# Last mixture computed densely, and the recurrence's reciprocal deviation moved to GpSimd

## The edit

In the recurrence the variance of each pair of tiles is kept per token in a tile of 128 x 2; GpSimd takes its reciprocal root by a first guess on the bits and three Newton steps, and PE widens it to all channels. Widening, normalising and the gate products move from slots 5 to 8 to slots 10 to 13, and the recurrence runs 142 slots behind. In the last stage each group of 512 tokens passes through all eight experts; VectorE adds the outputs with a share that is zero for the experts that were not chosen. Scatter, gather and combine go.

```diff
-    SHIFT = 9
+    SHIFT = 14
+    RSQRT_GUESS = 0x5F3759DF
+    NEWTON = 3
...
+            def inverse_std(pair):
+                n = count(OPS * pair + 1)
+                pool.wait_ge(s_var_sb, START + pair + 1)
+                pool.wait_ge(s_wide, START + pair)
+                pool.tensor_scalar(half_var[:, :], var[:, :], -0.5, None, ALU.mult).then_inc(s_newton, 1)
+                pool.tensor_scalar(rstd[:, :].bitcast(I32), var[:, :].bitcast(I32), -0.5, float(RSQRT_GUESS), ALU.mult, ALU.add).then_inc(s_newton, 1)
+                next(n)
+                for k in range(NEWTON):
+                    pool.wait_ge(s_newton, START + next(n))
+                    pool.tensor_tensor(part[:, :], rstd[:, :], rstd[:, :], ALU.mult).then_inc(s_newton, 1)
+                    pool.wait_ge(s_newton, START + next(n))
+                    pool.tensor_tensor(part[:, :], part[:, :], half_var[:, :], ALU.mult).then_inc(s_newton, 1)
+                    pool.wait_ge(s_newton, START + next(n))
+                    pool.tensor_scalar(part[:, :], part[:, :], 1.5, None, ALU.add).then_inc(s_newton, 1)
+                    pool.wait_ge(s_newton, START + next(n))
+                    pool.tensor_tensor(rstd[:, :], rstd[:, :], part[:, :], ALU.mult).then_inc(s_newton if k < NEWTON - 1 else s_rstd, 1)
...
+                        if g == 2 and b % 2 == 0 and j + b:
+                            inverse_std((IMG * j + b) // 2 - 1)
...
-                pe.matmul(var_at, core.mean_w[:, :], sq[:, :, :].rearrange("c b t -> c (b t)"), start=True, stop=True).then_inc(s_var, 1)
+                for b in range(2):
+                    mm = pe.matmul(var_at[:, b:b + 1], sq[:, b, :], core.mean_w[:, 0:1], start=True, stop=True)
+                mm.then_inc(s_var, 1)
+
+            def widen(pair):
+                pe.wait_ge(s_rstd, START + pair + 1)
+                for b in range(2):
+                    mm = pe.matmul(wide_at[:, b * TILE:(b + 1) * TILE], rstd[:, b:b + 1].broadcast_to([TILE, C]), core.ident[:, :], start=True, stop=True)
+                mm.then_inc(s_wide, 1)
...
-                    if s == 7:
+                    if s == 10:
+                        widen(q // 2)
+                    if s == 12:
                         gate(q // 2, 0, CG)
                         gate(q // 2, 1, 0)
-                    if s == 8:
+                    if s == 13:
...
+                act.activation(cent[:, b % 2, :], cent_at[:, b % 2 * TILE:(b % 2 + 1) * TILE], ACT.Identity, bias=b_cent[:, 0:1])
                 act.activation(sq[:, b % 2, :], cent_at[:, b % 2 * TILE:(b % 2 + 1) * TILE], ACT.Square, bias=b_cent[:, 0:1]).then_inc(s_sq, 1)
-
-            def inverse_std(pair):
-                flat = rstd[:, :, :].rearrange("c b t -> c (b t)")
-                act.preload_act_table_set(LOG_EXP)
-                act.wait_ge(s_var, START + pair + 1)
-                act.activation(flat, var_at, ACT.Ln, bias=core.norm.eps[1e-5][:, 0:1]).then_inc(s_ln, 1)
-                act.wait_ge(s_ln, START + pair + 1)
-                act.activation(flat, flat, ACT.Exp, scale=-0.5).then_inc(s_rstd, 1)
-                act.preload_act_table_set(SIG_TANH)
...
-                dve.wait_ge(s_rstd, START + pair + 1)
-                dve.scalar_tensor_tensor(out=v[:, :, :].rearrange("c b t -> c (b t)"), in0=cent_at, scalar=b_cent[:, 0:1],
-                                         in1=rstd[:, :, :].rearrange("c b t -> c (b t)"), op0=ALU.add, op1=ALU.mult).then_inc(s_v, 1)
+                dve.wait_ge(s_wide, START + pair + 1)
+                dve.tensor_tensor(v[:, :, :].rearrange("c b t -> c (b t)"), cent[:, :, :].rearrange("c b t -> c (b t)"), wide_at, ALU.mult).then_inc(s_v, 1)
+
+            def keep_variance(pair):
+                dve.wait_ge(s_var, START + pair + 1)
+                dve.wait_ge(s_rstd, START + pair)
+                dve.tensor_scalar(var[:, :], var_at, 1e-5, None, ALU.add).then_inc(s_var_sb, 1)
...
+    T, J = TOK // TILE, HALF // TILE
+    GROUPS, PER = T // J, TILE // E
+    SLOTS = GROUPS * E
...
-                ex.constants(pool)
-                ex.scatter_gpsimd(pool)
-                ex.combine_gpsimd(pool)
+                pool.memset(b2[:, :, :], 0.0).then_inc(s_const, 1)
+                for e in range(E):
+                    pool.memset(order[:, e:e + 1], float(E - e)).then_inc(s_const, 1)
...
+                def shift(b):
+                    if b == IMG // 2:
+                        pe.wait_ge(s_w, START + 16 * NPAR)
+                        for e in range(E):
+                            for c in range(K):
+                                at = e * K + c
+                                mm = pe.matmul(core.bank[5][:, at:at + 1], w1[:, e * HID + c * C:e * HID + (c + 1) * C], gain[:, 1, e:e + 1], start=True, stop=True)
+                        mm.then_inc(s_shift, 1)
...
+                def first(n, c):
+                    g, e = divmod(n, E)
+                    if n:
+                        pe.wait_ge(s_hid, START + K * (n - 1) + c + 1)
+                    pe.matmul(pre[c][:, :], w1[:, e * HID + c * C:e * HID + (c + 1) * C], u[:, g * HALF:(g + 1) * HALF], start=True, stop=True).then_inc(s_pre, 1)
...
+                def second(n, j):
+                    e = n % E
+                    if j == 0:
+                        if n >= 2:
+                            pe.wait_ge(s_acc, START + J * (n - 1))
+                        pe.wait_ge(s_hid, START + K * (n + 1))
                     for c in range(K):
-                        at = e * K + c
-                        mm = pe.matmul(core.bank[5][:, at:at + 1], w1[:, e * HID + c * C:e * HID + (c + 1) * C], gain[:, 1, e:e + 1], start=True, stop=True)
-                mm.then_inc(s_shift, 1)
-                ex.choose_tensor(pe)
-
-                def first(r):
-
+                        mm = pe.matmul(outs[n % 2][:, j * C:(j + 1) * C], hid[n % 3][:, c, j * TILE:(j + 1) * TILE], w2[:, e * HID + c * C:e * HID + (c + 1) * C],
+                                       start=(c == 0), stop=(c == K - 1))
+                    if j == J - 1:
+                        mm.then_inc(s_y, 1)
...
+                def residual(g):
+                    if g >= 2:
+                        pe.wait_ge(s_out, START + g - 1)
+                    for j in range(J):
+                        t = g * J + j
+                        pe.matmul(sums[g % 2][:, j * C:(j + 1) * C], X[:, t * TILE:(t + 1) * TILE], core.ident[:, :], start=True, stop=False)
+                        mm = pe.matmul(sums[g % 2][:, j * C:(j + 1) * C], share_t[:, t // PER, :], b2[:, t % PER, :], start=False, stop=True)
+                    mm.then_inc(s_x, 1)
...
+                for n in range(SLOTS + 2):
+                    if n == 5:
+                        pe.wait_ge(s_share, START + 1)
+                        for k in range(T // PER):
+                            mm = pe.transpose(sums[1][:, k * TILE:(k + 1) * TILE], share[:, k * TILE:(k + 1) * TILE], core.ident[:, :])
+                        mm.then_inc(s_turn, 1)
+                    if n % E == 0 and n:
+                        if n == E:
+                            pe.wait_ge(s_share_t, START + 1)
+                            pe.wait_ge(s_b2, START + 16 * PER)
+                        residual(n // E - 1)
                     for c in range(K):
-                        mm = pe.matmul(pre[r][:, c * TILE:(c + 1) * TILE], ex.w1[r][:, c * C:(c + 1) * C], ex.xt[r][:, :], start=True, stop=True)
-                    return mm
-
-                def second(r, expert):
-
-                    for c in range(K):
-                        mm = pe.matmul(outs[r][:, 0:C], hid[r][:, c * TILE:(c + 1) * TILE], w2[:, bass.ds(expert * HID + c * C, C)],
-                                       start=(c == 0), stop=(c == K - 1))
-                    return mm
-
-                ex.blocks_tensor(pe, first, second)
-                ex.combine_tensor(pe)
+                        if n < SLOTS:
+                            first(n, c)
+                        if n >= 2:
+                            second(n - 2, c)
...
+                act.wait_ge(s_step, START + 2)
+                act.activation(share[:, :], share[:, :], ACT.Exp).then_inc(s_exp, 1)
                 act.preload_act_table(ACT.Gelu)
-                act.wait_ge(s_shift, START + 1)
-                for e in range(E):
-                    of = slice(e * HID, (e + 1) * HID)
-                    act.activation(w1[:, of], w1[:, of], ACT.Copy, scale=gain[:, 0, e:e + 1]).then_inc(s_scaled, 1)
-                ex.scatter_scalar(act)
-                act.wait_ge(s_scaled, START + E)
-
-                def copy_w1(r, expert):
-                    return act.activation(ex.w1[r][:, :], w1[:, bass.ds(expert * HID, HID)], ACT.Copy)
-
-                def activated(n, r, expert):
-                    act.wait_ge(ex.s_o, START + lag(n))
+                act.wait_ge(s_shift, START + 2)
+                for n in range(SLOTS):
+                    e = n % E
```

(185 more changed lines are left out.)

26 lines of the change are left out of this document (13 added, 13 removed).

## The computation

```python
def _ln_t(v, eps=1e-05):
    m = jnp.mean(v, axis=-1, keepdims=True)
    s = jnp.var(v, axis=-1, keepdims=True)
    return (v - m) / jnp.sqrt(s + eps)
```

```python
logits = xt @ Wr + br
probs = jax.nn.softmax(logits, axis=-1)
top_p, top_idx = jax.lax.top_k(probs, TOP_K)
weights = top_p / top_p.sum(axis=-1, keepdims=True)
...
xe = xn[None, :, :] * ln_g[:, None, :] + ln_b[:, None, :]
h = jax.nn.gelu(jnp.einsum('end,edh->enh', xe, W1) + b1[:, None, :], approximate=False)
y = jnp.einsum('enh,ehd->end', h, W2) + b2[:, None, :]
...
out = (weights[:, :, None] * sel).sum(axis=1)
```

## The kernel as it stood

| | |
|---|---|
| device time, median of 3 runs | 5942.21 us (5939.36 to 5943.2) |
| the profiled execution's own time | 5942.8 us, span 5940.3 us, granted PE clock 0.872 |
| busy share: PE, PEld, DVE, ACT, POOL | 79%, 67%, 55%, 45%, 43% |
| DMA | 445.35 MB, mean 75 GB/s |

### Profiler output for the unedited kernel

How to read it: one execution, slowest core, us unless ns; L and a number is a source line. 1 busy time by engine, 2 the same in 40 slices (tenths; PEclk the granted TensorE clock), 3 DMA queues, 4 the chain that set the end, 5 groups by cost and what they waited for, 6 DMA issues and landing times. The chain is left out here.

```text
span 5940.3 us, 122279 instructions
## 1 busy us (share of the span) xinstructions
PE 4702.7 (79%) x45770; PEld 4004.7 (67%) x45770; DVE 3277.8 (55%) x8799; ACT 2702.5 (45%) x6650; POOL 2580.7 (43%) x2967
## 2 busy tenths in 40 slices
PE   5666659999999999999999998787334369585596
PEld 3333359999999999999999988332331269333595
DVE  2554557766666666666666633666896435114121
ACT  2333335555555555555555522343323246224585
POOL 1433448666666666665556600001331264301644
PEclk9555579999999999999999999998767689798798
DMA  1111134333333333333333200000000334112232
GB/s 42 62 44 49 61 115 147 119 116 100 114 100 114 102 114 100 114 107 110 99 114 106 89 2 2 4 0 2 0 0 14 114 105 113 33 46 59 89 101 73
DMA packets 290128, 445.35 MB, mean 75 GB/s; under 512 B 41348, under 2 KB 186886, under 8 KB 281350
## 3 DMA queue, kind: packets, MB, share of 16 engines
q1 hardware_dynamic: 273158, 403.95, 21.1%
q0 software_dynamic: 16384, 33.59, 1.9%
HBM read 340.06 MB, written 97.39 MB: 74 GB/s over the span
## 5 line engine op out<-in xcount | busy, mean ns | idle before, releaser
L896 PE MATMUL bank<-dg_table,dg_one_hot 128*128 128x144 bf16 x27648 | 1906.7, 228 | 12.7 <-ACT dg_one_hot L1005 10.5
L896 PEld LDWEIGHTS bank<-dg_table,dg_one_hot 128*128 128x128 bf16 x27648 | 1831.2, 101 | 32.1 <-issue 14.3
L1077 DVE TENSOR_TENSOR dg_products<-bank,dg_weight 128x432 f32<-128x432 f32 x1536 | 916.3, 600 | 54.2 <-POOL dg_folded L843 33.2
L834 POOL TENSOR_TENSOR dg_products<-dg_products 128x576 f32<-128x576 f32 x512 | 719.4, 1405 | 386.4 <-DVE dg_products L1077 202.1
L837 POOL TENSOR_TENSOR dg_products<-dg_products 128x288 f32<-128x288 f32 x512 | 406.7, 794 | 506.7 <-DVE dg_one_hot L1063 506.2
L1047 DVE TENSOR_TENSOR bank<-bank,dg_gate_c 128x8 f32<-128x8 f32 x1024 | 177.3, 173 | 791.6 <-ACT bank L969 784.5
L1000 ACT ACTIVATE dg_cell_distance<-dg_index,dg_minus_cell 128x1152 bf16<-128x1152 bf16 x384 | 478.4, 1246 | 20.5 <-DMA dg_index<-cell_index 20.3
L971 ACT ACTIVATE dg_tanh_cell<-bank 128x8 f32<-128x8 f32 x1024 | 181.3, 177 | 651.0 <-DVE bank L1050 651.0
L1005 ACT ACTIVATE dg_one_hot<-dg_cell_distance 128x1152 bf16<-128x1152 bf16 x384 | 444.9, 1159 | 50.6 <-PE bank L896 49.7
L876 PE MATMUL bank<-dg_hidden,dg_v_w 128*128 128x8 f32 x2048 | 355.7, 246 | 76.5 <-DVE dg_hidden L1055 66.9
L876 PEld LDWEIGHTS bank<-dg_hidden,dg_v_w 128*128 128x128 f32 x2048 | 316.4, 192 | 131.1 <-DVE dg_hidden L1055 124.9
(11 more groups left out here) (425 smaller groups left out, 8501.3 us busy)
## 6 DMA issues: line engine op xcount, KB each, us to landing
dg_index<-cell_index SPq DMA_DIRECT2D x512, 288.0 KB, 3.3
dg_table<-window_table SPq DMA_DIRECT2D x64, 1728.0 KB, 9.0
tap_weight<-df_weight SPq DMA_DIRECT2D x16, 1296.0 KB, 4.8
dg_weight<-tap_weight SPq DMA_DIRECT2D x64, 324.0 KB, 9.4
window_table<-df_windows SPq DMA_DIRECT2D x16, 864.0 KB, 3.5
ex_slot_inputs<-ex_slots_in SPq DMA_DIRECT2D x40, 256.0 KB, 3.7
ex_slots_in<-ex_slot_inputs SPq DMA_DIRECT2D x40, 256.0 KB
ex_slot_outputs<-ex_slots_out SPq DMA_DIRECT2D x40, 256.0 KB, 2.4
```

Source lines behind the costliest of these rows:

```text
L834: pool.tensor_tensor(by[:, 0:4, :], by[:, 0:4, :], by[:, 4:8, :], ALU.add).then_inc(s_add, 1)
L896: mm = pe.matmul(bank(tri)[:, at * UNIT:(at + 1) * UNIT], hot[n % HELD][c][:, tap * TILE:(tap + 1) * TILE], table[k][:, c, g, e, :], start ...
L1077: dve.tensor_tensor(prod[n % 2][:, m * PER_BANK:(m + 1) * PER_BANK, :].rearrange("p t (w c) -> p (t w) c", c=GC), bank(TRI * q + tri)[:, 0 ...
```

## Measured

Run time went up by 7.7%.

The changed kernel took 6393.58 us (median, 6389.45 to 6483.72) against 5942.83, so it is 451 us slower. Over the means of the fast executions the ratio is 1.0775, 95% interval 1.0738 to 1.0812. 6308 us was forecast, 6250 to 6365.

The account below looks back on a forecast made before the run. The prediction took TensorE to bound the kernel at both places, the last stage and the recurrence. Its sum was 5942 + 436 (last stage) - 70 (recurrence) = 6308 us, range 6250 to 6365.

Parts of the forecast that it names:

- +436: Last stage after the norms: dense computation of 512 blocks takes 940 us where 504 stood, so 436 us slower.
- 940: Last stage after the norms: 901 us of expert passes, 29 of residual and output-bias products, about 10 of filling and last store.
- change little: The norms ahead of the last stage's expert products: claimed to change little, with no size given.
- the 70 us saved in the recurrence: Recurrence: 84 us saved over some 28 pairs of tiles, less five exposed steps of about 2.3 us, giving -70.
- 3 us off each of 28 pairs of tiles: Recurrence: 3 us saved of the 5.6 us between tiles with and without the reciprocal deviation, 84 us in all.
- five steps more at the end: End of the recurrence: five more exposed steps, about 2.3 us each, taken off the 84 us saved.
- may eat part of it: Recurrence: GpSimd's 14 small operations, chained by waits, may use up part of the saving; no size given.
- The way named to a time that is not slower: Last stage: product pairs overlap, costing one record's time; stage about 475 us, kernel near 5845 us; chance of faster 0.02.

## Review

### Why the prediction was wrong in the time and right on the larger half

**The main cause of the outcome is the dense last mixture.** With this change alone the kernel became 437.7 us slower, 6379.66 against 5941.93, of the 451 us measured. TensorE does 128 passes of 512 tokens through one expert at some 7.08 us; leaving out two of the eight experts, 32 passes, took 226.7 us off. The routing, scatter, gather and combine that went were worth about 230 us, and 144 blocks of products became 512. The prediction had +436 from the same rows, a 128-column f32 product at 0.223 us and a 512-column one at 0.868. That the term came out within 2 us is partly luck, since two small errors cancel: the stage behind the norms took 933 us, not 940, and the norms, which were to "change little", became some 7 us longer (128.9 us against 121.5 from the stage before to their end), since the products with the experts' shifts sit in their chain (9.47 us in the changed kernel's trace).

**The step that failed is the 70 us saved in the recurrence.** The prediction took 3 us off each of 28 pairs of tiles (a tile is 128 tokens in 16 slots, and each slot samples and does one step of the recurrence), 84 us, less five steps more at the end. Of GpSimd's work it said that it "may eat part of it", and gave it no price. Measured, the 27 pairs behind the first step took 2260.7 us where 2280.3 stood before, 20 us less. What was to be removed did go: in the median 3.4 us of a pair went, 1.8 of them with the stall of the table loads and 1.6 because TensorE's granted clock no longer falls to 0.50 behind it, as it had in 20 of the 27 pairs. The prediction named only the first of these, so that its 3 us fit the two together is luck. What was added was not priced. GpSimd's 14 tiny operations hold it 4.1 us, its folds are late, VectorE waits inside a step, and slots 10 and 11 give back 2.0 us. With one Newton step instead of three, which leaves out eight of the 14, slot 11 fell from 4.51 to 2.85 us, the 27 pairs took 2213.8 us, and sampling and recurrence up to the last slot became 64 us shorter.

**A stretch that the sum left out.** Ahead of the first step of the recurrence the sampling runs alone. GpSimd is busy 215 of 265 us there, and VectorE waits for its folds already in the kernel before, 32 of the 33 us of the whole stage. With the recurrence's change alone the first step came 34 us later, of which five more slots of 1.96 us are 10. In each of the four pairs of that stretch TensorE now waits for GpSimd's result and then for the normalised tokens (5.5 and 10.7 us in all, none and 1.5 before), and around each of the four waits for the tokens its granted clock falls to 0.50 for 6.8 us, where it stood at 1.00 before. One of these waits in the changed kernel with the clock behind it, and the clock of the stretch before:

```profile
978.05 2.07 PE L959 MATMUL bank<-dg_v,dg_u_w 128*128 128x256 f32 x4 [2.69 <-DVE dg_v L1115]
```

```profile
977.50:984.20 6.70, 6.15 (x34) 5.24 (x35) 3.25 (x6) 1.89 (x3) 3.32 (x6) 0.50 0.19 51
```

```profile
835.00:1085.00 250.00, 237.77 (x3588) 231.69 (x3586) 196.13 (x295) 136.21 (x147) 206.23 (x261) 1.00 0.45 147
```

By estimate, with half of each 6.8 us counted as lost, waits and clock are up to 28 us and so cover the 24 that are left; no run took them apart. With one Newton step the first step came 17 us sooner. From the first step to the last slot the stage then took 31 us less, of which some 12 are the five steps that no longer lie there. So 34 later, 31 less and five steps of 2.06 us at the end make the 13 us that the changed kernel lost beyond the dense mixture's cost, where 70 were to be saved.

**And the clock of the last steps.** The recurrence runs 142 slots behind the sampling, so its last 142 steps come when the sampling is over. The five added ones were priced at 2.3 us each and cost 2.06 where the clock holds at 2.4 GHz. But at 1.2 GHz a step takes 3.11 us, for it is TensorE's products, the idle ones that fill each step among them, that then take all of it. With the change to the recurrence alone the kernel lost 117 us with 16 idle products a step, and 9 us with 22, where the clock stayed up. So this change by itself is worth about nothing, and whether 9 or 117 us are lost hangs on the clock behind it. In the first measurement of the changed kernel 13 us beyond the dense mixture's cost were lost, in a second one 116. What makes the clock fall in one and hold in another stays open.

The way named to a time that is not slower, a product at the cost of one record, did not come: in the long dense stream the records of the 128-column products start 0.112 us apart, two a product, as in the blocks before.

### What to carry to other kernels

Work moved to an engine with idle time still has a place in that engine's queue: look up who waits for the next instruction behind it, and in which stretch the engine has no idle time. Price small operations by their number, not by their elements. Skipping work by routing pays as long as moving the rows costs less than the products saved; here 230 us of moving and waiting saved 368 of 512 blocks, which at 7.08 us for four of them are some 650 us of f32 products. A stall of TensorE can cost twice: in the kernel before 1.6 us of clock came behind 1.8 us of waiting.

### What the runs showed of the hardware

TensorE's granted clock fell to 1.2 GHz during the last steps of the recurrence and stayed there for 316 us and more, while its records left no gap. It stayed up at 2.4 GHz with 22 idle products a step instead of 16 (179.45 of 180.00 us busy). The longest stretch, in the second measurement of the changed kernel:

```profile
3525.00:3841.00 316.00, 316.00 (x2210) 314.92 (x2210) 67.76 (x397) 52.04 (x298) 3.50 (x8) 0.50 0.00 1
```

The Trainium skill, "TensorE: Matmul & The Clock Gate", section "What's actually happening", says that the throttled state is the default and that activity releases it. The run with more products agrees. In the other the records show TensorE busy throughout at half its clock, and there the measurement decides. The medians of two measurements of the same kernel differed by 104 us (6393.58 and 6497.69); their profiled executions differed by 66 us, which the steps at half clock account for.

In the kernel before the clock also fell for 3.4 us at a time behind TensorE's stall of 1.45 us, in 20 of the 27 pairs and not in the other seven, and a slot's 27 sampling products took 3.44 us in such a fall where they take 1.85.
